# Unrolled attention units, scan decay in PSUM, and double-buffered norms between the phases of a transformer/scan block

**Trace summary.** The page is one execution under the profiler, slowest core; times in us unless marked ns, Lnnn a source line. Parts: engine busy times, 40 slices in busy tenths (PEclk is TensorE's granted clock), DMA queues, the critical chain, the costliest instruction groups (busy, mean ns, idle before and its releaser), DMA issues. The chain is left out here.

```text
span 6555.7 us, 130442 instructions
## 1 busy us (share of the span) xinstructions
PE 5790.3 (88%) x40132; PEld 1876.3 (29%) x40132; DVE 5401.3 (82%) x8884; ACT 4376.6 (67%) x5001; POOL 1370.4 (21%) x1612
## 2 busy tenths in 40 slices
PE   4699985999999999999965676499999999999996
PEld 4122221333323332333212222123333333333331
DVE  4788966888888888888957999688888888888885
ACT  2477762777777777777754444177777777777774
POOL 0122211212211221122113444122212221222110
PEclk8799996999999999999977888699999999999998
DMA  3344314344334433443310000243344433443341
GB/s 124 63 71 71 58 30 74 70 86 88 68 72 88 88 67 73 88 87 62 68 35 10 0 0 0 54 82 70 73 85 87 79 69 81 88 88 63 78 77 47
DMA packets 260708, 436.39 MB, mean 67 GB/s; under 512 B 80304, under 2 KB 101936, under 8 KB 259120
## 3 DMA queue, kind: packets, MB, share of 16 engines
q1 hardware_dynamic: 260144, 428.70, 33.2%
HBM read 168.96 MB, written 47.86 MB: 33 GB/s over the span
## 5 line engine op out<-in xcount | busy, mean ns | idle before, releaser
L847 DVE TENSOR_REDUCE ffn_half_max<-banks 128x1 f32<-128x512 f32 x6144 | 3800.1, 681 | 638.6 <-PE banks L600 602.9
L721 ACT ACTIVATE ffn_probs<-banks 128x1024 f32<-128x1024 f32 x3072 | 2984.6, 1021 | 766.9 <-PE banks L617 745.1
L617 PE MATMUL banks<-ffn_q_stack,ffn_k_stack 64*128 64x512 bf16 (+1 forms) x12288 | 2466.7, 379 | 64.0 <-ACT ffn_probs L721 38.6
L600 PE MATMUL banks<-ffn_k_stack,ffn_q_stack 64*128 64x512 bf16 x6144 | 2164.4, 385 | 77.8 <-DMA ffn_q_stack<-ffn_q_parts 56.4
L627 PE MATMUL banks<-ffn_probs,ffn_v 128*32 128x512 f32 x12288 | 1636.5, 605 | 0.0
L617 PEld LDWEIGHTS banks<-ffn_q_stack,ffn_k_stack 64*128 64x128 bf16 (+1 forms) x12288 | 772.1, 94 | 1520.5 <-ACT ffn_probs L721 1021.9
L600 PEld LDWEIGHTS banks<-ffn_k_stack,ffn_q_stack 64*128 64x128 bf16 x6144 | 574.4, 94 | 921.5 <-DVE ffn_half_max L847 667.9
L847 DVE TENSOR_REDUCE first_half_max<-banks 128x1 f32<-128x512 f32 x1024 | 634.5, 682 | 105.1 <-PE banks L600 102.8
L824 POOL CAST ffn_max_parts<-ffn_negmax 128x16 bf16<-128x16 f32 x192 | 37.9, 198 | 2837.2 <-DVE ffn_negmax L852 1968.5
L721 ACT ACTIVATE first_probs<-banks 128x1024 f32<-128x1024 f32 x512 | 498.8, 1021 | 171.2 <-PE banks L617 168.5
L1373 PE MATMUL banks<-scan_hc,ident 128*128 128x512 f32 x512 | 306.8, 730 | 169.2 <-POOL scan_hc L1474 168.3
(11 more groups left out here) (223 smaller groups left out, 3783.2 us busy)
## 6 DMA issues: line engine op xcount, KB each, us to landing
ffn_k_stack<-ffn_k_parts SPq DMA_DIRECT2D x576, 128.0 KB
ffn_q_stack<-ffn_q_parts SPq DMA_DIRECT2D x576, 128.0 KB, 9.2
ffn_xk<-node_values SPq DMA_DIRECT2D x48, 512.0 KB, 4.1
ffn_xq<-node_values SPq DMA_DIRECT2D x48, 512.0 KB, 5.3
ffn_xv<-node_values SPq DMA_DIRECT2D x48, 512.0 KB, 6.4
ffn_oT<-ffn_ctx_sb SPq DMA_DIRECT2D x768, 32.0 KB, 2.0
ffn_xr<-node_values SPq DMA_DIRECT2D x48, 512.0 KB, 4.0
ffn_rspread<-reciprocals SPq DMA_DIRECT2D x192, 128.0 KB
```

The costliest lines, as they stand in the source:

```text
L600: nc.tensor.matmul(a_bank(key), qs[pa][rows, 4 * b + pair, qb * P:(qb + 1) * P], ks[pa][rows, 4 * b + pair, half * HALF:(half + 1) * HALF] ...
L617: return nc.tensor.matmul(out[:, b, :], ks[p][rows, at, kb * P:(kb + 1) * P], qs[p][rows, at, (g % 2) * HALF:(g % 2 + 1) * HALF], start=ma ...
L721: nc.scalar.activation(probs[:, at:at + 2, :], b_banks(key), ACT.Exp).then_inc(s.b_taken, 1)
L847: nc.vector.tensor_reduce(half_max[:, g % 2, r % 2, (r % 8) // 2, b, r // 8:r // 8 + 1], a_bank(key), AX.X, ALU.max, negate=True).then_inc ...
```

**Starting point.**

- time, median of 3 runs: 6554.88 us (6554.55 to 6556.29)
- profiled execution: its own time, its span: 6557.48 us, 6555.7 us
- busy: TensorE, VectorE, ScalarE, GpSimd: 5790.3, 5401.3, 4376.6, 1370.4 us
- mean granted clock of TensorE, share of full speed: 0.941
- instruction queues (q8 and q14): 7.69 MB, 0.5% of the DMA engines

**Reference program.**

```python
x = L0_attn_a_x                                  # (4, 1024, 128) f32; B, S, C
x = x + attn(layernorm(x), ...)                  # 16 heads of 8, softmax, projection
x = x + ffn(layernorm(x), ...)                   # 6 nodes, below
x = x + scan(layernorm(x), ...)                  # selective scan, below
x = x + ffn(layernorm(x), ...)                   # same weights again
return x

def ffn(inputs, ew, act_w, We, be, Wq, Wk, Wv, Wo, g, b):    # 8 heads of 16
    nodes = {-1: inputs}
    for c in range(6):
        q, k, v = (ew[c, i] * (nodes[src_i] @ We[e_i] + be[e_i]) for i in range(3))
        nodes[c] = act_w[c] * mha(q, k, v, Wq[c], Wk[c], Wv[c], Wo[c]) + q
    return layernorm(nodes[5]) * g + b

def scan(x, W_in, W_out, conv_w, conv_b, A_log, D_param):    # 32 states n, 128 channels d
    u, delta, BC = split(x @ W_in.T, 3)
    u = causal_conv4(u, conv_w) + conv_b; delta = softplus(delta)
    A = -exp(A_log).T; Bm, Cm = BC[..., :32], BC[..., 32:64]
    # over time, for each d and n
    h = h * exp(delta * A) + Bm * u;  y = sum_n h * Cm
    return (y + u * D_param) @ W_out.T
```

**Modification.** The attention loops become Python loops, so that every unit is written out with constant counts. `between` is rewritten: written out over its 8 groups, two buffers for the intermediates, all loads issued at the start, the ffn's affine norm as two VectorE operations with beta added on GpSimd, the norm ahead of a phase applied on ScalarE, and the Exp and Ln of softplus made at the end for whole batches. In the scan the decay lies in PSUM (banks 0, 1 and 6, 7); the spreads of B and C share banks 2 and 3; `hc` has three buffers; and TensorE's accumulation is split in halves that stand between the spreads.

```diff
 # in pe, act, dve and pool alike (and sp, with units // 2 - 2)
-            with loop(nc, pe, 0, units // 2 - 1) as i:
+            for i in range(units // 2 - 1):
                 u = 2 * i + 1
...
 # between, vector
+                def add(j):
+                    at = j % 2
+                    tiles = node_tiles(j)
+                    node_ln.inverse(nc, dve, j)
...
+                    for t in range(4):
+                        op = nc.vector.scalar_tensor_tensor(
+                            out=scaled[at][:, t, :], in0=tiles(t), scalar=node_ln.mean_var[at][:, t, 0:1],
+                            in1=gb[:, 0, :], op0=ALU.subtract, op1=ALU.mult)
+                    op.then_inc(scaled_ready, 1)
+                    dve.wait_ge(scaled_ready, j + 1)
+                    dve.wait_ge(biased, j + 1)
+                    for t in range(4):
+                        row = xres[:, 4 * j + t, :]
+                        op = nc.vector.scalar_tensor_tensor(
+                            out=row, in0=scaled[at][:, t, :], scalar=node_ln.rdev[at][:, t:t + 1], in1=row,
+                            op0=ALU.mult, op1=ALU.add)
+                    op.then_inc(x_ready, 1)
...
 # between, scalar
+                def normalise(j):
+                    act.wait_ge(x_ln.shift_ready, j + 1)
+                    wait(act, xT_done, j - 1)
+                    for t in range(4):
+                        op = nc.scalar.activation(xn[j % 2][:, t, :], xres[:, 4 * j + t, :], ACT.Identity,
+                                                  scale=x_ln.rdev[j % 2][:, t:t + 1], bias=x_ln.shift[j % 2][:, t:t + 1])
+                    op.then_inc(x_normed, 1)
...
+                def take(j):
...
+                    nc.scalar.activation(scan["delta"][:, j * HALF:(j + 1) * HALF], banks[:, delta_bank, :], ACT.Relu)
+                    nc.scalar.activation(mag[:, b, half * HALF:(half + 1) * HALF], banks[:, delta_bank, :], ACT.Abs)
...
+                for j in range(NG):
+                    more = j + 1 < NG
+                    if add_node and more:
+                        node_ln.root(nc, act, j + 1)
+                    if x_ln:
+                        if not add_node and more:
+                            x_ln.root(nc, act, j + 1)
+                        normalise(j)
+                        if scan and j > 0:
+                            take(j - 1)
+                        if add_node and more:
+                            x_ln.root(nc, act, j + 1)
+                        copy_turned(j)
+                if scan:
+                    take(NG - 1)
+                    act.wait_ge(taken, NG)
+                    for b in range(B):
+                        nc.scalar.activation(mag[:, b, :], mag[:, b, :], ACT.Exp, scale=-1.0).then_inc(emag_ready, 1)
...
+                        nc.scalar.activation(mag[:, b, :], mag[:, b, :], ACT.Ln, bias=ones[:, :]).then_inc(log_ready, 1)
...
 # selective_scan
-        b_bank, c_bank, y_bank = (0, 6), 2, 4
+        bc_bank, y_bank = 2, 4
+        decay = [banks[:, k:k + 2, :].rearrange("p a n -> p (a n)") for k in (0, 6)]
...
+                    wait(pe, c_out, b * N)
+                    spread_rows(0, "b_parts").then_inc(b_spread, 1)
                     for n in range(N):
...
+                        pe.wait_ge(bu_ready, b * N + n + 1)
+                        spread_rows(n, "c_parts").then_inc(c_spread, 1)
                         if n >= 2:
+                            accumulate(n - 2, 0)
+                        if n < N - 1:
+                            pe.wait_ge(c_out, b * N + n + 1)
+                            spread_rows(n + 1, "b_parts").then_inc(b_spread, 1)
+                        if n >= 2:
+                            accumulate(n - 2, 1).then_inc(y_added, 1)
...
-                        nc.vector.tensor_tensor_scan(hs[n % 2][:, :], decay[n % 2][:, :], bu[n % 2][:, :], 0.0,
+                        nc.vector.tensor_tensor_scan(hs[n % 2][:, :], decay[n % 2], bu[n % 2][:, :], 0.0,
                                                      ALU.mult, ALU.add).then_inc(h_ready, 1)
...
-                        nc.gpsimd.tensor_tensor(hc[n % 2][:, :], hs[n % 2][:, :], c_sb[n % 2][:, :],
+                        nc.gpsimd.tensor_tensor(hc[n % 3][:, :], hs[n % 2][:, :], c_sb[n % 2][:, :],
                                                 ALU.mult).then_inc(hc_ready, 1)
```

More of the change, by code:

```diff
@@ L809, in _ @@
             act_unit(act, 0, 0, "first")
-            with loop(nc, act, 0, units // 2 - 1) as i:
+            for i in range(units // 2 - 1):
                 u = 2 * i + 1
@@ L891, in _ @@
             dve_unit(dve, 0, 0, "first")
-            with loop(nc, dve, 0, units // 2 - 1) as i:
+            for i in range(units // 2 - 1):
                 u = 2 * i + 1
@@ L955, in _ @@
             pool_unit(pool, 0, 0, "first")
-            with loop(nc, pool, 0, units // 2 - 1) as i:
+            for i in range(units // 2 - 1):
                 u = 2 * i + 1
@@ L1079, in _ @@
             sp_unit(sp, 0, 0, "first")
-            with loop(nc, sp, 0, units // 2 - 2) as i:
+            for i in range(units // 2 - 2):
                 u = 2 * i + 1
@@ L1093, in _, with __init__, variance, root @@
                 sp.wait_ge(s.node_stored, cnt(units, 16, 16))
+class RowNorm:
+    def __init__(self, ph, name, eps):
+        self.eps = eps
+        two = lambda n, shape: [ph.sb(f"{name}_{n}{k}", shape) for k in range(2)]
+        self.stats, self.mean_var, self.var_eps = two("stats", [P, 4, 6]), two("mean_var", [P, 4, 2]), two("var_eps", [P, 4])
+        self.dev, self.rdev, self.shift = two("dev", [P, 4]), two("rdev", [P, 4]), two("shift", [P, 4])
+        self.stats_done = ph.sem(f"{name}_stats_done")
+        self.aggr_done = ph.sem(f"{name}_aggr_done")
+        self.var_ready = ph.sem(f"{name}_var_ready")
+        self.dev_ready = ph.sem(f"{name}_dev_ready")
+        self.rdev_ready = ph.sem(f"{name}_rdev_ready")
+        self.shift_ready = ph.sem(f"{name}_shift_ready")
+    def variance(self, nc, dve, tiles, j):
+        at = j % 2
+        for t in range(4):
+            last = nc.vector.bn_stats(self.stats[at][:, t, :], tiles(t))
+        last.then_inc(self.stats_done, 1)
+        dve.wait_ge(self.stats_done, j + 1)
+        for t in range(4):
+            last = nc.vector.bn_aggr(self.mean_var[at][:, t, :], self.stats[at][:, t, :])
+        last.then_inc(self.aggr_done, 1)
+        dve.wait_ge(self.aggr_done, j + 1)
+        nc.vector.tensor_scalar(self.var_eps[at][:, :], self.mean_var[at][:, :, 1], self.eps, None,
+                                ALU.add).then_inc(self.var_ready, 1)
+    def root(self, nc, act, j):
+        act.wait_ge(self.var_ready, j + 1)
+        nc.scalar.activation(self.dev[j % 2][:, :], self.var_eps[j % 2][:, :], ACT.Sqrt).then_inc(self.dev_ready, 1)
+    def inverse(self, nc, dve, j):
+        dve.wait_ge(self.dev_ready, j + 1)
+        nc.vector.reciprocal(self.rdev[j % 2][:, :], self.dev[j % 2][:, :]).then_inc(self.rdev_ready, 1)
+        dve.wait_ge(self.rdev_ready, j + 1)
+    def shifts(self, nc, dve, j):
+        nc.vector.scalar_tensor_tensor(out=self.shift[j % 2][:, :], in0=self.mean_var[j % 2][:, :, 0], scalar=-1.0,
+                                       in1=self.rdev[j % 2][:, :], op0=ALU.mult, op1=ALU.mult
+                                       ).then_inc(self.shift_ready, 1)
 def between(nc, banks, xres, ident, tag, nodes=None, ln_gb=None, add_node=False, to_nodes=False, scan=None,
@@ L1101, in between @@
         ph = Phase(nc, ctx, tag)
[L1102 to L1114, removed]
+        if add_node:
+            gb = ph.sb("gb", [P, 2, C])
+            nt = ph.sb("nt", [P, NG, HALF])
+            scaled = [ph.sb(f"scaled{k}", [P, 4, C]) for k in range(2)]
+            node_ln = RowNorm(ph, "node_ln", 1e-6)
+            loaded = [ph.sem(f"loaded{j}") for j in range(NG)]
+            turned, scaled_ready, biased, x_ready = (ph.sem(n) for n in ("turned", "scaled_ready", "biased", "x_ready"))
+        x_ln = RowNorm(ph, "x_ln", 1e-5) if to_nodes or scan else None
+        if x_ln:
+            xn = [ph.sb(f"xn{k}", [P, 4, C]) for k in range(2)]
+            xT = [ph.sb(f"xT{k}", [P, HALF]) for k in range(2)]
+            x_normed, xT_done, xT_copied = (ph.sem(n) for n in ("x_normed", "xT_done", "xT_copied"))
+        const = ph.sem("const")
+        stored = [ph.sem(f"stored{k}") for k in range(2)]
         if scan:
@@ L1140, in stack @@
[L1140 to L1152, removed]
+                    for j in range(NG):
+                        sp.dma_start(nt[:, j, :], nodes[NODES * B + j // 2][:, (j % 2) * HALF:(j % 2 + 1) * HALF]
+                                     ).then_inc(loaded[j], 16)
+                        if j == 0:
+                            sp.dma_start(gb[:, :, :], ln_gb).then_inc(const, 16)
+                            if scan:
+                                sp.dma_start(w_in[:, :], scan["w_in"]).then_inc(w_loaded, 16)
@@ L1158, in group @@
```

(196 more changed lines are left out.)

122 lines of the change are left out of this document (47 added, 75 removed).

**Estimate beforehand.** Each place had its own limit: VectorE in the scan, loop jumps in attention, TensorE's wait and ScalarE's table loads in the scan's entry. Savings of 118, 46, 48 and 32 us sum to 244: 6311, say 6315 us; range 6265 to 6385.

**Outcome.** The edit saved 3.5% of the run time.

The kernel takes 6323.11 us (median of 4 runs, 6319.55 to 6330.27) against 6554.72 us before: ratio 0.9648, 95% interval 0.9632 to 0.9665, so 231.6 us less. The profiled execution took 6330.27 us with a span of 6328.5 us.

What follows compares the result with a forecast made beforehand.

Steps and rivals of the forecast that it cites:

- the scan's decay in PSUM: Scan: a scan with its decay in PSUM should not stand still until GpSimd is done; 118 us saved.
- four terms: Savings forecast: scan 118 us, attention 46, the scan's entry 48, the two other entries and the end 32; sum 244 us.
- the scan's entry: Scan's entry, 138 us: TensorE's 49.3 us wait and ScalarE's table loads; 7.5 us a group estimated, 48 us saved.
- the other entries and the end: The two other entries and the end: with the same chains, estimated to give 32 us together.
- the one that set a state to 3.65 us: Scan: VectorE about 3.5 us, TensorE and ScalarE loop nearly the same, so 3.65; 128 x 0.92 = 118 us saved.
- The attention's term: Attention: VectorE idles 1.83 us where the loop jumps back; written out, 3 + 11 + 11 jumps go, 46 us saved.
- The step that failed took them to have the same chains: The two other entries and the end: assumed to have the same chains as the scan's entry, 32 us together.
- The rival: Attention: written-out units starve for instructions, some 7 us each over 56 units, 390 us lost, about 6700 us; slower 0.04.

**Why the prediction was right.**

It gave 6315 us and the time is 6323.11 us. The main cause, the scan's decay in PSUM, was read rightly. That the sum came within 8 us is in part luck: of its four terms only the scan's entry was right in size; the scan's and that of the other entries and the end were each some 24 us too large, and the attention's was too small, by 22 us when its loops were put back and by 29 in the phases' times (74.6).

- **The scan's decay in PSUM is the largest single cause: 92.7 us of 231.6.** The argument was that a scan with two operands in SBUF stands still while GpSimd makes its product, because the first scan, with GpSimd idle, took 2.29 us and later ones 3.42. It holds: with only the decay put back into SBUF the kernel took 6415.82 us and the scan phase its old 643 us; with the decay in SBUF and GpSimd's product halved, so that it ended 0.07 us before the scan began, every scan took 2.29 us again. The Trainium skill says so too ("SBUF — State Buffer", section "Who interferes with whom"): "A DVE instruction with two SBUF inputs contends with a GpSimd instruction that reads SBUF". These runs agree, 3.43 us against 2.29, and also with its statement that a VectorE instruction with at most one SBUF input, outside the two-port modes, does not contend: bu, from PSUM and SBUF, took 1.19 us under the product.
- **The size of that term was too large: 118 us forecast, about 93 measured.** The step that failed is the one that set a state to 3.65 us, for all 128. The ring of VectorE, TensorE, ScalarE and TensorE again takes 3.73 us, 0.28 of it in four hand-offs. And the first four states of a batch take about 4.5 us, since TensorE comes to them at a granted clock of 0.50 after an idle stretch (18.9 us before the first batch, over 7 before the others). Four states in each of four batches at 4.5 in place of 3.65 are 14 us, the other 112 at 0.08 are 9 us: 23 of the 25 that are missing.
- **The attention's term was too small, and rested on the wrong thing: 46 us forecast, 67.9 measured** by putting all the loops back. The forecast counted 25 jumps at 1.83 us from one stall on "issue". Only the first ffn attention had such stalls (ten, 20.1 us), the second none, and with all the loops put back neither had them: that attention stayed 25.5 us below its old time, so the loop alone does not make them. The larger part of the 67.9 us is in every unit inside a loop, 93.01 us against 91.82 written out: the 44 such units of the two ffn attentions, at 1.19 us, are 52 us. There the engines work out the count for each wait in a register, and a unit written out waits for a constant (130442 instructions before, 106170 after; in one unit before, TensorE has 203 register operations and VectorE 132, after none). That this work is what costs is an inference from these counts: no run kept the loop and left it out. Each engine adds its part: with TensorE alone written out a unit took 92.40 us, with VectorE also 92.14. No row of the trace before could have told it, for all of its middle units are in the loop: the 1.86 us between one of 93.01 and one of 94.87 is the jump alone.
- **The scan's entry was right: 48 us forecast, 50.0 measured.** The argument was that TensorE waits 49.3 us for the normed rows while three table loads a group stand in ScalarE's order. With Exp and Ln made in every group again 29.5 us of the gain was lost, with 23 table loads of 1.28 us in the entry where the kernel after has 3 and the kernel before 24; what gave the other 20 us was not told apart.
- **The two other entries and the end were taken too lightly: 32 us forecast, 8.0 measured** (the end 10.0; the entries got 1.6 and 0.4 us longer). The step that failed took them to have the same chains as the scan's entry. The other entries and the end have no Exp and no Ln. Before, a group of an entry took 3.41 us on VectorE's and ScalarE's chain; after, 3.42, for ScalarE's order is now the chain. Timeline of the first entry after the change, the instructions that follow one another:

```profile
980.13 1.63 ACT L1318 ACTIVATE enter_ffn_xn<-xres,enter_ffn_x_ln_shift,enter_ffn_x_ln_rdev 128x128 f32<-128x128 f32 x4
...
981.81 1.12 PE L1228 MATMUL banks<-ident,enter_ffn_xn 128*128 128x128 f32 x4 [2.31 <-ACT enter_ffn_xn L1318]
...
982.96 0.60 ACT L1326 ACTIVATE enter_ffn_xT<-banks 128x512 f32<-128x512 f32 x1 [1.21 <-PE banks L1228]
983.46 0.20 ACT L1126 ACTIVATE enter_ffn_x_ln_dev<-enter_ffn_x_ln_var_eps 128x4 f32<-128x4 f32 x1
983.55 1.64 ACT L1318 ACTIVATE enter_ffn_xn<-xres,enter_ffn_x_ln_shift,enter_ffn_x_ln_rdev 128x128 f32<-128x128 f32 x4
```

  Norm, transpose, copy and root take 3.42 us from one norm to the next, because ScalarE waits for the copy of one group before it norms the next. Two buffers don't help an order that has no place for them.
- **The rival, that units written out would starve for instructions, did not come.** Its price, 7 us a unit, was read from no row. Most middle units take 91.82 us, and the two instruction queues moved 6.60 MB in place of 7.69: 62 and 59 bytes for each instruction executed, and 61 with all the loops put back, so a loop seems to save no transfer of instructions here. A few units are longer, in the second ffn attention by some 10 us together (one took 97.27 us); they are most of why that attention gave 13.3 us and not the 26 of its 22 units. Instructions were not what they waited for: in each unit above 92 us TensorE waits for the transfer that brings it the row maxima, 0.25 to 3.57 us. Its waits for that transfer in the second ffn attention, before and after, and the one of the longest unit:

```profile
PE banks L617 <- DMA ffn_q_stack<-ffn_max_rows: 3.6, 1, 3.6
```

```profile
PE banks L617 <- DMA ffn_q_stack<-ffn_max_rows: 10.3, 8, 3.6
```

```profile
4388.68 0.58 PE L617 MATMUL banks<-ffn_q_stack,ffn_k_stack 64*128 64x512 bf16 x1 [2.71 <-DMA ffn_q_stack<-ffn_max_rows]
```

  After that wait of 2.71 us TensorE ran at a granted clock of 0.50 for 3 us (4389 to 4392) and 0.64 for 4 more, and the unit took 5.4 us more than 91.82.

What stays open: the 15.6 us of the first attention. That phase took 794.8 to 817.6 us in the seven profiled executions of this program and its variants, in no order that their edits explain, so no cause is shown for them.

**What to carry to other kernels.**

Where VectorE and GpSimd work at the same time, look for VectorE instructions of the same shape with two durations, one of them with GpSimd idle: the difference times the count is what one operand in PSUM gives back, up to the next ring of engines, whose hand-offs and whose clock at the start of a batch have to be counted. For a loop, compare a unit inside it with the same unit written out, in a trial if need be: here the larger cost sat in every unit, and a stall at the jump only in some. Two buffers pay only if the engine's own order lets the next group start before the last one ends; check that order for each use of a shared helper, for the gain of one use says little about another.

**What the runs showed of the hardware.**

- The scan and GpSimd's product of SBUF operands exclude each other nearly whole. With the decay in SBUF, scans that began 0.58, 1.07 and 1.28 us before the product's end took 2.73, 3.22 and 3.43 us, in place of 2.29 without overlap: each is longer by its overlap less 0.14 us. The row of such a scan begins while it is still held, so a wait shows as duration and not as idle time. One of them, with its product:

```profile
3486.37 2.35 POOL L1555 TENSOR_TENSOR scan_hc<-scan_hs,scan_c_sb 128x1024 f32<-128x1024 f32 x1 [2.22 <-DVE scan_hs L1532]
3487.66 3.22 DVE L1532 TENSOR_TENSOR_SCAN scan_hs<-scan_decay,scan_bu 128x1024 f32<-128x1024 f32 x1
```

- The stall at a loop's jump comes and goes with the program: in one attention ten of 1.81 to 2.54 us on VectorE, in a second attention with the same loop none. In the kernel after with its loops put back the first attention has none, and in the second the ten units with a jump are 0.6 to 1.7 us longer. The Trainium skill ("Runtime: NRT & Kernel Launch", section "Instruction fetch mechanics") has a reason, a taken branch whose target isn't in the instruction window is fetched by DMA first; that the stalls come and go fits it, but no run here shows what was in the window.
